# Products without a reader in the self statistics, and smaller parts of f32 products in the apply stage

### What is the reference?

```python
B, N, C, H, M, CC = (8, 256, 320, 20, 77, 192)

def fq_sym(x, bits=8):
    qmax = 2.0 ** (bits - 1) - 1.0
    delta = jnp.maximum(jnp.max(jnp.abs(x)), 1e-08) / qmax
    return jnp.clip(jnp.round(x / delta), -qmax - 1.0, qmax) * delta
...
q, k, v = fq_sym(x @ Wq), fq_sym(ctx @ Wk), fq_sym(ctx @ Wv)
scores = jnp.einsum('bhnd,bhmd->bhnm', q, k) * dh ** (-0.5)
w = fq_zero(jax.nn.softmax(scores, axis=-1))     # scale from the largest of all weights
out = jnp.einsum('bhnm,bhmd->bhnd', w, v)
return out @ Wo + bo
...
h = attention(layer_norm(x, ln1_g, ln1_b), layer_norm(x, ln1_g, ln1_b), Wq1, Wk1, Wv1, Wo1, bo1, heads)
x = x + h
h = attention(layer_norm(x, ln2_g, ln2_b), ctx, Wq2, Wk2, Wv2, Wo2, bo2, heads)
```

### What does the change do?

In the project phase and the self statistics, products of the identity with itself are added (nobody reads their result): around the exchange of the maxima, three in each of the steps 5 to 9 and two in each step of the drain. Three context projections move from steps 83, 85 and 87 to steps 2 to 4, and two from steps 1 and 3 to 0 and 1. The first turned queries are copied by ScalarE and the first keys by VectorE, and the two kinds alternate.

In the apply stage each "out" and "Q" product is cut in three, and the parts stand behind different pairs of heads. The turned queries become bf16 transposes, in two pieces in place of three. "xT" and "Q" come one batch later. The norm's scaling and the value integers (from the second item on) go from VectorE to GpSimd; oT and the turned rows have two buffers.

```diff
+    def warm_bank(self, pe, bank, products):
+        for _ in range(products):
+            pe.matmul(self.G.psum[:, bank * 512:bank * 512 + 128], self.G.ident[:, :], self.G.ident[:, :],
+                      start=True, stop=True)
...
 # project_phase
                 pe.wait_ge(made.sem, 3)
+                pe.wait_ge(*copied.at(B - 1, len(PROJECTED)))
+                P.warm_bank(pe, 4, WARM_FOUND)
                 shared.tensor_share(pe)
+                P.warm_bank(pe, 4, WARM_SHARED)
...
+WARM_FOUND, WARM_SHARED, WARM_FILL, WARM_DRAIN = 4, 6, 3, 2
+FILL_STEPS = (5, 10)
...
 # statistics_phase
-        first_chunks = k_chunks + q_chunks
+        first_chunks = [c for pair in itertools.zip_longest(k_chunks, q_chunks) for c in pair if c]
...
-            for n, c in zip((1, 3, 83, 85, 87), range(EARLY_CONTEXT + START_CONTEXT, 2 * B - LATE_CONTEXT)):
+            for n, c in zip((0, 1, 2, 3, 4), range(EARLY_CONTEXT + START_CONTEXT, 2 * B - LATE_CONTEXT)):
                 turns.setdefault(n, []).append((c // 2, "ctx", (c % 2,)))
...
                     for i, kind, js in turns.get(n, []):
                         turn_chunk(i, kind, js)
+                    if own_kv and FILL_STEPS[0] <= n < FILL_STEPS[1]:
+                        P.keep_warm(pe, WARM_FILL)
+                    if own_kv and STEPS <= n <= last_step:
+                        pe.wait_ge(max_ready, STEPS)
+                        P.warm_bank(pe, 0, WARM_DRAIN)
...
 # apply_phase
-        CHUNKS = [(0, 1), (2, 3), (4,)]
-        USES = {1: [("q", 1)], 2: [("out", 0)], 3: [("q", 2)], 4: [("out", 1)], 5: [("Q", 0)], 6: [("q", 0)],
-                7: [("Q", 1)], 8: [("xT", 0), ("xT", 1)]}
+        CHUNKS = [(0, 1, 2, 3), (4,)]
+        THIRDS = (0, 1, 2)
+        PIECES = {1: [("q", 1, 0), ("Q", 1, 2)], 2: [("out", 0, 0), ("Q", 1, 0)], 3: [("out", 0, 1), ("Q", 1, 1)],
+                  4: [("out", 0, 2)], 5: [("xT", 1, 0)], 6: [("q", 0, 0), ("Q", 0, 0)],
+                  7: [("out", 1, 0), ("Q", 0, 1)], 8: [("out", 1, 1), ("Q", 0, 2)], 9: [("out", 1, 2), ("xT", 0, 0)]}
...
-        LAG = {("q", 0): -1, ("q", 1): 0, ("q", 2): 0, ("Q", 0): 2, ("Q", 1): 2}
+        LAG = {("q", 0): -1, ("q", 1): 0, ("xT", 0): 2, ("xT", 1): 2, ("Q", 0): 3, ("Q", 1): 3}
+        DRAIN = 3 if own_kv else 1
...
 # gpsimd
+                def values(i):
+                    scaled_values(i)
+                    if i >= 2:
+                        g.wait_ge(*pv_done.at(i - 2, PAIRS))
+                    g.wait_ge(*v_scaled_ready.at(i, 1))
+                    for s in range(2):
+                        last = value_integers(nc.gpsimd, i, s)
+                    last.then_inc(v_ready.sem, 1)
+
+                def normalise(i):
+                    norm.gpsimd(g, i)
+                    if i >= 1:
+                        banks.wait_filled(g, use[i - 1, "xT", 0])
+                        banks.wait_filled(g, use[i - 1, "xT", 1])
+                    norm.rows_normalised(g, nc.gpsimd, i)
...
+                    for i in range(batches + 2):
+                        if i >= 2:
+                            normalise(i - 2)
+                        if i + 1 < batches:
+                            values(i + 1)
...
 # tensor
-                                last = nc.tensor.matmul(banks[m][:, n * N + t * 128:n * N + (t + 1) * 128],
-                                                        int_rows(G, i, t)[:, j * 128:(j + 1) * 128],
-                                                        G.ident_bf16[:, :], start=True, stop=True)
+                                last = nc.tensor.transpose(
+                                    banks[at].bitcast(BF16)[:, n * N + t * 128:n * N + (t + 1) * 128],
+                                    int_rows(G, i, t)[:, j * 128:(j + 1) * 128], G.ident_bf16[:, :])
                     elif kind == "out":
-                        pe.wait_ge(*o_copied.at(i, O_TILES))
-                        for k in range(O_TILES):
-                            last = nc.tensor.matmul(banks[m][:, 0:C], oT[:, k, c * 128:(c + 1) * 128], wo[:, k, :],
-                                                    start=k == 0, stop=k == O_TILES - 1)
+                        pe.wait_ge(*o_copied.at(i, k + 1))
+                        last = nc.tensor.matmul(banks[at][:, 0:C], oT[:, i % 2, k, c * 128:(c + 1) * 128], wo[:, k, :],
+                                                start=k == order[0], stop=k == order[-1])
```

More of the change, by code:

```diff
@@ L272, in vector_norm, with rows_normalised @@
             return
-        v.wait_ge(*self.rstd_ready.at(i, 1))
+        self.rows_normalised(v, nc.vector, i)
+    def rows_normalised(self, eng, ops, i):
+        x = self.P.G.x
+        eng.wait_ge(*self.rstd_ready.at(i, 1))
         for t in range(HALVES):
-            last = nc.vector.tensor_scalar(self.xn[:, t, 0:C], rows(x, i, t),
-                                           self.mv[:, t, 0:1], self.rstd[:, t:t + 1], ALU.subtract, ALU.mult)
+            last = ops.tensor_scalar(self.xn[:, t, 0:C], rows(x, i, t),
+                                     self.mv[:, t, 0:1], self.rstd[:, t:t + 1], ALU.subtract, ALU.mult)
             if self.used[-1] > TAIL:
-                last = nc.vector.tensor_scalar(self.xn[:, t, C:C + TAIL], rows(x, i, t)[:, C - TAIL:C],
-                                               self.mv[:, t, 0:1], self.rstd[:, t:t + 1], ALU.subtract, ALU.mult)
+                last = ops.tensor_scalar(self.xn[:, t, C:C + TAIL], rows(x, i, t)[:, C - TAIL:C],
+                                         self.mv[:, t, 0:1], self.rstd[:, t:t + 1], ALU.subtract, ALU.mult)
             last.then_inc(self.xn_ready.sem, 1)
@@ L977, in __init__, with __getitem__, wait_free, wait_filled @@
         self.empty = [P.event(f"bank_{b}_read", 0).sem for b in range(2)]
[L979 to L996, removed]
+    def __getitem__(self, use):
+        return self.tiles[use[0]]
+    def wait_free(self, pe, use):
+        if use[1]:
+            pe.wait_ge(self.empty[use[0]], use[1])
+    def wait_filled(self, eng, use):
+        eng.wait_ge(self.fill[use[0]], use[1] + 1)
+    def wait_read(self, eng, use):
+        eng.wait_ge(self.empty[use[0]], use[1] + 1)
+    def filled(self, use):
+        return self.fill[use[0]], 1
+    def read(self, use):
+        return self.empty[use[0]], 1
 class TurnedNorm(Norm):
-    def __init__(self, P, gb, copies, tail_twice=False):
+    def __init__(self, P, gb, copies, tail_twice=False, store=None):
         super().__init__(P, None, gb, tail_twice)
         self.copies = copies
-        self.turned = P.sb("turned", [CKS[0], copies, 3, N])
+        self.turned = P.sb("turned", [CKS[0], copies, 3, N]) if store is None else store
         self.turned_in_psum = P.event("turned_in_psum", 2)
@@ L1514, in wait_scores @@
                         if i == 0:
-                            chunk = next(c for c, (k2, js) in enumerate(first_chunks) if k2 == kind and tile in js)
-                            pe.wait_ge(first_read, chunk + 1)
+                            chunks = k_chunks if kind == "k" else q_chunks
+                            pe.wait_ge(first_read[kind], next(c for c, (_, js) in enumerate(chunks) if tile in js) + 1)
                         else:
@@ L1650, in _ @@
                             .then_inc(context_read, 1)
+                for c, (kind, js) in enumerate(first_chunks):
+                    if kind == "q":
+                        act.wait_ge(first_filled, c + 1)
+                        copy_chunk(start_bank(c), 0, kind, js, copy).then_inc(first_read[kind], 1)
                 for n in range(TOTAL):
@@ L1778, in apply_phase, with value_integers @@
             ctx_max_ready = P.event("ctx_max_ready", 2)
-            norm = TurnedNorm(P, G.qw["l0c_gb"], 1)
+            free = G.qw["l0s_wqkv"][:, :, :].rearrange("p k c -> p (k c)")[:, 0:2 * 3 * N]
+            norm = TurnedNorm(P, G.qw["l0c_gb"], 2, store=free.rearrange("p (a k n) -> p a k n", a=2, n=N))
             maxima = P.sb("maxima", [128, B])
             shared = SharedMaxima(P, 3, 0, 2)
+        def value_integers(ops, i, s):
+            kp = key_tiles[0]
+            out = V[0:kp, i % 2, :, :].rearrange("p t (m s a r) -> p (t m) s a r", s=2, a=2, r=SLOT)
+            src = v_scaled[0:kp, :].rearrange("p (m s a d) -> p m s a d", s=2, a=2, d=DH)
+            return ops.tensor_scalar(out[:, :, s, :, s * DH:(s + 1) * DH], src[:, :, s], MAGIC, None, ALU.subtract)
         k_turned = lambda i, r, j, k: (
@@ L1843, in bank_use @@
                     elif kind == "xT":
-                        last = norm.transpose(pe, i, ((0, 1), (2,))[c], banks[m])
+                        last = norm.transpose(pe, i, ((0, 1), (2,))[c], banks[at])
                     else:
[L1846 to L1851, removed]
@@ L1852, in bank_use @@
-                    last.then_inc(*banks.filled(m))
+                        banks.wait_read(pe, use[i, "xT", k // 2])
+                        ck = CKS[k]
```

(38 more changed lines are left out.)

95 lines of the change are left out of this document (54 added, 41 removed).

### Where does the old version spend its time?

One profiled execution on the slowest core, in us unless ns is written; L12 is line 12 of the kernel. 1 busy time (PEld: TensorE's weight loads), 2 busy tenths in 40 slices (PEclk: granted clock), 3 DMA queues, 4 the chain that ended last, 5 costly groups with the idle time before them and its releaser, 6 DMA issues. The chain is left out here.

```text
span 942.4 us, 15006 instructions; the slowest of 8 cores (919.2 to 942.4 us)
## 1 busy us (share of the span) xinstructions
PE 805.8 (86%) x5400; PEld 456.8 (48%) x5400; DVE 500.9 (53%) x978; ACT 440.5 (47%) x945; POOL 195.8 (21%) x392
## 2 busy tenths in 40 slices
PE   4998889999887799988688777989988899689875
PEld 3555432333323344444444434666756566457653
DVE  3667475888606776786577734125334413441621
ACT  0221246888846666773056673104725310580450
POOL 1003264566204000100366520010010001001000
PEclk9999955999957789999789996999999999688997
DMA  8300000000000000000500000220024223200000
GB/s 235 72 1 1 0 1 2 1 2 2 2 1 1 1 1 1 1 2 0 211 35 1 2 1 16 95 74 16 1 74 172 78 71 93 64 1 1 1 1 14
DMA packets 10135, 31.76 MB, mean 34 GB/s; under 512 B 2768, under 2 KB 6384, under 8 KB 9296
## 3 DMA queue, kind: packets, MB, share of 16 engines
q1 hardware_dynamic: 9776, 29.34, 9.6%
q10 hardware_dynamic: 288, 1.48, 0.6%
HBM read 30.48 MB, written 0.33 MB: 33 GB/s over the span
## 5 line engine op out<-in xcount | busy, mean ns | idle before, releaser
L1685 DVE TENSOR_REDUCE max_all<-units 128x4 f32<-128x1024 f32 (+1 forms) x120 | 143.5, 1200 | 40.7 <-PE units L1527 20.2
L1657 ACT ACTIVATE l0s_statistics_E<-units,scalars 128x512 f32<-128x512 f32 x160 | 105.4, 688 | 33.9 <-PE units L1552 32.8
L1972 ACT ACTIVATE l0s_apply_E<-units,scalars 128x1024 f32<-128x1024 f32 x80 | 87.4, 1117 | 30.0 <-PE units L1866 30.0
L1552 PE MATMUL units<-l0s_statistics_shifted,arena 32*128 32x256 bf16 x320 | 66.8, 307 | 10.0 <-ACT l0s_statistics_E L1657 9.9
L2054 DVE TENSOR_SCALAR l0s_apply_E_int<-l0s_apply_E 128x1024 bf16<-128x1024 f32 x80 | 54.9, 687 | 30.5 <-ACT l0s_apply_E L1972 30.4
L1657 ACT ACTIVATE l0c_statistics_E<-units,scalars 120x512 f32<-120x512 f32 x80 | 50.7, 684 | 24.8 <-PE units L1549 24.8
L1565 PE MATMUL units<-l0s_statistics_E,l0s_statistics_ones 128*32 128x256 f32 x640 | 61.5, 464 | 0.8 <-ACT l0s_statistics_E L1657 0.8
L1177 PE MATMUL units<-l0s_wqkv_sb,project_turned 128*128 128x320 f32 x192 | 58.9, 451 | 1.5 <-DVE project_turned L1024 1.5
L167 PE MATMUL units<-ident_sb 128*128 128x128 f32 x212 | 31.4, 310 | 19.9 <-DMA ident_sb<-in_ident 11.2
L1177 PEld LDWEIGHTS units<-l0s_wqkv_sb,project_turned 128*128 128x128 f32 x192 | 35.5, 195 | 20.8 <-issue 9.7
L1894 PE MATMUL units<-l0s_apply_E_int,l0s_apply_V 128*32 128x256 bf16 x320 | 34.8, 302 | 12.5 <-DVE l0s_apply_E_int L2054 8.9
(11 more groups left out here) (383 smaller groups left out, 1593.2 us busy)
## 6 DMA issues: line engine op xcount, KB each, us to landing
arena<-in_l0f_w SPq DMA_DIRECT2D x1, 3840.0 KB, 13.2
weights<-in_l1f_w SPq DMA_DIRECT2D x1, 3840.0 KB, 13.2
x_sb<-in_x SPq DMA_DIRECT2D x1, 1920.0 KB, 18.3
arena<-in_l0f_w SPq DMA_DIRECT2D x1, 1600.0 KB, 16.3
weights<-in_l1f_w SPq DMA_DIRECT2D x1, 1600.0 KB, 16.3
arena<-in_l_wo SPq DMA_DIRECT2D x1, 1600.0 KB, 7.4
l0s_wqkv_sb<-in_l0s_wqkv ACTq DMA_DIRECT2D x1, 1440.0 KB, 9.7
weights<-in_l1s_wo SPq DMA_DIRECT2D x1, 800.0 KB, 5.2
```

Source lines behind the costliest of these rows:

```text
L1552: return nc.tensor.matmul(exp_bank(i * U + u)[0:key_parts, n * N:(n + 1) * N], k_of(i, j, r, k * 128, k * 128 + key_parts), shifted[r:r + ...
L1657: nc.scalar.activation(E[0:key_parts, m % E_UNITS, 0:cols], exp_bank(m)[0:key_parts, 0:cols], ACT.Exp, scale=S[0:key_parts, SCORE:SCORE + ...
L1685: nc.vector.tensor_reduce(G.max_all[:, i * HALVES:(i + 1) * HALVES, AT_ONCE * p:AT_ONCE * (p + 1)] .rearrange("p t h -> p h t"), scores_of ...
L1972: nc.scalar.activation(E[0:kk, n % BUFFERS], unit(n)[0:kk, :, 0:KT * N], ACT.Exp, scale=S[0:kk, SCORE:SCORE + 1]).then_inc(exp_ready.sem, 1)
```

### How long did it take before?

| | us |
|---|---|
| time, median of 3 runs | 934.76 (929.62 to 937.26) |
| the profiled execution's own time | 944.23 |
| its span (slowest core; the others from 919.2) | 942.4 |
| TensorE busy | 805.8 |
| VectorE busy | 500.9 |
| ScalarE busy | 440.5 |
| GpSimd busy | 195.8 |

### What was predicted before the run?

TensorE was taken to set the pace, at half clock in the self statistics and nearly full in the apply stage. Gains of 10 + 5 = 15 us, cut to 13 for the clock's uncertain return, gave 922 us, range 907 to 934.

### What happened to the run time?

Change in run time: +7.0%.

The changed kernel takes 1010.22 us (median of 6 runs, 1001.09 to 1028.87) against 934.92 us (median of 6 runs): ratio 1.0703, 95% interval 1.0643 to 1.0763.

A forecast was written before the change was run, and what follows sets the result against it.

The forecast's parts named there:

- Self statistics, 10 us forecast: Self statistics: kept clock and moved context products gain 4 us in the fill and 8 in the drain, less 2: 10 us.
- Self apply loop, 8 us gain forecast: Self apply stage: parts between pairs replace bursts of six f32 products that starve ScalarE, recovering about 8 us.
- Norm and value integers on GpSimd, "which has room": Self apply stage: norm and value integers leave VectorE for GpSimd, which has room; no separate size was given.
- One more batch behind the last pair, 5 us, of which 2 are won back: Self apply stage's end: one more batch of query products costs about 5 us, of which 2 are won back at the start.
- The strongest way to be slower: Self statistics' fill stays at half clock despite added products, and the apply drain's 5 us are not won back: about 944 us.

### Why was the prediction wrong?

**The main cause of the outcome.** In the self apply stage the new order makes TensorE wait for PSUM banks that VectorE has not read yet, twice a batch for up to 2.92 us (27.0 us in the loop), and such a wait is followed by some 5 us at half clock (1.2 GHz for 2.4). On core 1 the loop over 80 pairs of heads grew from 141.0 to 185.4 us: TensorE idle 19.4 us more, and busy 24.6 us more for about the same work. With the apply stage of the kernel before put back into the changed kernel the loop was 141.0 us again. With ten products that nobody reads placed inside each of these waits, turned queries came no sooner, the granted clock was 1.00 over the middle of the loop (0.62 to 0.78 without) and the loop took 160.8 us. That is the run that shows that the half clock comes with TensorE's waits and what it costs; its 24.6 us are a net figure, as the added products took time of their own and the clock rose above that of the kernel before (0.96 over the loop for 0.88). The Trainium skill, page "TensorE: Matmul & The Clock Gate", Part 1, says that the default state is throttled and that activity releases the throttle. The trace agrees in that the clock fell behind such waits and stayed when they were filled (0.72 over the loop without the added products, 0.96 with them).

The share of the waits themselves, about 20 us, is TensorE's idle time in the trace; no run took the waits away alone. With VectorE's reads one step earlier the loop took 171.9 us, and with the split undone as well 166.1 us, but in both another bank wait took the place of part of the first (10.6 and 9.3 us ahead of the query products). In the second of these orders no bank wait was over 1.6 us and the clock over the loop was still 0.74; why it stays down there is open. One part of the change, the turned rows and query products one batch later, was never taken back by itself, and an order with all of the change's parts and no such wait was not found. So which parts could be kept at no cost stays open.

**Self statistics, 10 us forecast.** The mechanism was right: the clock is kept or comes back earlier, and the drain no longer has context products ahead of its exponentials. The size was off by half. With the added products and the moved context products alone (apply stage as before) the kernel took 932.4 us, ratio 0.9952 (0.9918 to 0.9985) to the kernel before, about 4.5 us. The sum was made on the slowest core of an execution that took 944.23 us, ten more than the median, because just this core got its clock back late. There the apply stage did start 15.3 us earlier; on core 1 it was 4.7 us. And the moved products took up to 2.49 us each in the fill at half clock, for 1.34 at full; they were counted at 2 us together, but core 5's first exponential started 7.9 us later than before, and core 1's 2.2.

**Self apply loop, 8 us gain forecast.** This step failed. It took TensorE's waits ahead of the products with V (12.5 us) and of the scores, called them the price of bursts, and let the parts remove them. They did shrink, from 11.9 to 4.1 us on core 1. But it never followed the banks: after the change the turned queries stand right behind turned rows in the same bank. TensorE needs the bank behind pair 6 or behind pair 1, and VectorE reads the rows in its step 6 or step 0, where it first waits for that pair's exponential and rounds it, and in step 0 also copies outputs and takes the maximum of an earlier batch's new queries. The new wait was 27.0 us in the loop of core 1, a term that the sum did not have. The prediction also took the clock of the loop (0.91 to 1.00 from 320 us on before) as given. It fell to 0.62 to 0.78, and the 24.6 us of busy time that this cost are the larger half of the loop's growth.

**Norm and value integers on GpSimd, "which has room".** Half right. In the loop they cost nothing: with both back on VectorE the loop was 186.7 us for 185.4. In the stage's end the norm stands in the chain, 1442 ns an instruction for 445 on VectorE, and there the return gained 6.4 us.

**One more batch behind the last pair, 5 us, of which 2 are won back.** Mis-sized. From the last exponential to the cross statistics' first it went from 41.4 to 58.1 us, 16.7 us. Of these 6.4 us are the norm. The rest goes with 36 records of query products for 24 (18.3 us busy for 8.0, the last 12 at half clock) and the waits between them; it was not split further. The 2 us did not come back: from the statistics' last exponential to the stage's first, core 1 took 19.1 us for 16.3 before, and with the old apply stage in the changed kernel 15.8.

**The strongest way to be slower**, that the clock stays at half in the statistics' fill, was the wrong one. With the added products the clock of core 5 was 1.00 from 140 to 160 us, where it had been 0.50, and the loss came from the stage that was counted as a gain.

### What carries over to other kernels?

Before cutting a product into parts that hold a buffer longer, write down for each buffer who fills it, who empties it, and how many steps of the slowest engine's loop lie in between. Here the parts took 7.8 us out of the waits ahead of the products with V and brought 27.0 us of waits for banks. On TensorE a wait also costs what the clock takes behind it: here 24.6 us of busy time beside 19.4 us of idle time. So compare the granted clock of the stretch, and size the gain on a core of a typical execution. Products that nobody reads belong inside the waits: there they brought the loop from 185.4 to 160.8 us, while 80 of them, one ahead of every pair, made it 4 us longer.

### What was not expected of the hardware?

A wait of 2.78 us in a loop that is otherwise dense was followed by half clock: the first score products behind it took 0.60 us for 0.39. With two such waits a batch the clock of the loop was 0.72 (0.88 before), and it did not settle to the loop's end. Nor does the length of one wait decide. With VectorE's reads earlier and the products whole, TensorE stayed at full clock behind a wait of 1.22 us and was at half behind one of 1.59. In the kernel before, core 1 has the same three short waits (0.33, 0.30 and 0.71 us) around 351, 369 and 386 us; behind the first two the clock stayed at 1.00, behind the third it was 0.80 over the next 5 us. Ten bf16 transposes a batch in place of ten plain products changed neither the clock (0.89 for 0.88) nor the time (ratio 1.0006).
